# Softmax-weighted values brought into channel order through a scratch in HBM, in place of transposes

### What is the reference?

```python
h = _ada_norm(x, cond, ln1_g, ln1_b, ada1_w, ada1_b)
q, k, v = (_split_heads(h @ w + b) for w, b in ((wq, bq), (wk, bk), (wv, bv)))
q, k = _apply_rotary(q, sin, cos), _apply_rotary(k, sin, cos)
attn = softmax(where(mask, q @ k.T / sqrt(HD), -inf))
out = (attn @ v).transpose(0, 2, 1, 3).reshape(B, S, H)
x = x + out @ wo + bo
h = _ada_norm(x, cond, ln2_g, ln2_b, ada2_w, ada2_b)
x = x + gelu(h @ ff_w1 + ff_b1) @ ff_w2 + ff_b2
```

### What does the change do?

The mixed rows are no longer transposed. SP writes `oT` to a scratch in HBM in two halves and reads back the 16 channel rows of each head, so that `on` has channels on partitions. The sums of all 16 heads go from `oT` into a 128x32 tile, VectorE inverts them there, SP writes them to a second scratch and reads them back repeated over the 16 channels of each head (`rbc`). VectorE multiplies the two (128x512) into `onf`. `mix_affine` goes: the value bias times wo is added once to the output bias, by two matmuls in the setup. In VectorE's order `invert` stands where the first `normalise` stood, the one `normalise` behind the mean and variance, and `on_upper` behind `maxima(s, 6)`, which came after it before. The three PSUM banks `mb` are shared by fewer uses.

```diff
-        rec = sb("rec", [P, NT, NH])
-        on = sb("on", [P, NT, D])
+        sums = sb("sums", [P, NH * SEQ // P])
+        rsum = sb("rsum", [P, NH * SEQ // P])
+        on = sb("on", [P, KD, SEQ])
+        rbc = sb("rbc", [P, KD, SEQ])
         onf = sb("onf", [P, KD, SEQ])
         onT = sb("onT", [P, 2, KD, SEQ], F32R)
 
+
+        mixed = nc.dram_tensor("mixed", (2, QUADS, P, SEQ), F32, kind="Internal").ap()
+        rsums = nc.dram_tensor("rsums", (2, NH, SEQ), F32, kind="Internal").ap()
...
+            def put_mixed(n, par, c):
+
+                if live(n):
+                    wait(sp, ot_ready, 4 * n + 2 * c + 2)
+                    sp.dma_start(mixed[par, 2 * c:2 * c + 2].rearrange("g p n -> p g n"),
+                                 oT[:, par, 2 * c:2 * c + 2, :]).then_inc(mix_put[c], 16)
+                    for g in (2 * c, 2 * c + 1):
+                        sp.dma_start(sums[32 * g:32 * g + 32, :], oT[HD:P:VW, par, g, :]).then_inc(sums_in, 16)
+
+            def get_mixed(n, par, c):
+
+                if live(n):
+                    wait(sp, mix_put[c], 16 * (n + 1))
+                    wait(sp, on_f, n)
+                    rows = mixed[par, 2 * c:2 * c + 2].rearrange("g (j r) n -> (g j) r n", r=VW)
+                    sp.dma_start(on[:, c, :], rows[:, 0:HD, :]).then_inc(mix_in[c], 16)
+
+            def put_rsum(n, par):
+
+                if live(n):
+                    wait(sp, rsum_ready, n + 1)
+                    sp.dma_start(rsums[par].rearrange("h (k n) -> (h k) n", k=8), rsum[:]).then_inc(rsum_put, 16)
+
+            def get_rsum(n, par):
+
+                if live(n):
+                    wait(sp, rsum_put, 16 * (n + 1))
+                    for c in range(KD):
+                        rows = rsums[par, 8 * c:8 * c + 8].rearrange("h (o n) -> h o n", o=1)
+                        sp.dma_start(rbc[:, c, :], rows.to_broadcast([8, HD, SEQ])).then_inc(rsum_in, 16)
+
             def iteration(b, par, hb):
+                put_mixed(b - 1, 1 - par, 1)
                 if live(b):
                     wait(sp, mrow_ready, 2 * b + 2)
                     maxima_to_stacks(par, 1)
+                get_mixed(b - 1, 1 - par, 1)
                 if live(b) and live(b + 4):
                     wait(sp, x_loaded[par], (hb + 2) * 16)
                     load_x(b + 4, par)
+                put_rsum(b - 1, 1 - par)
+                get_rsum(b - 1, 1 - par)
                 if live(b + 1):
                     wait(sp, mrow_ready, 2 * b + 3)
                     maxima_to_stacks(1 - par, 0)
+                put_mixed(b, par, 0)
+                get_mixed(b, par, 0)
 
             pipeline(sp, iteration)
+            put_mixed(NB - 1, 1, 1)
+            get_mixed(NB - 1, 1, 1)
+            put_rsum(NB - 1, 1)
+            get_rsum(NB - 1, 1)
...
-            def mix_affine(n):
-
-                if live(n):
-                    wait(act, ont_done, n + 1)
-                    wait(act, ont_ready, n)
-                    for k in range(KD):
-                        a = nc.scalar.activation(onf[:, k, :], bank(U_ONT)[:, k * SEQ:(k + 1) * SEQ], ACT.Identity,
-                                                 bias=vec[:, V_BV + k:V_BV + k + 1])
-                    a.then_inc(on_f, 1)
...
+                step(v.tensor_copy(bv_cols, vec[:, V_BV:V_BV + KD].rearrange("p (k o) -> p k o", o=1).to_broadcast([P, KD, P])))
...
-            def normalise(n, t):
-
-                if live(n):
-                    src = bank(U_BT[t])[:].rearrange("p (h e) -> p h e", e=VW)
-                    wait(dve, bt_done, 2 * n + t + 1)
-                    v.reciprocal(rec[:, t, :], src[:, :, HD]).then_inc(rec_ready, 1)
-                    wait(dve, rec_ready, 2 * n + t + 1)
-                    wait(dve, ont_done, n)
-                    v.tensor_tensor(on[:, t, :].rearrange("p (h e) -> p h e", e=HD), src[:, :, 0:HD],
-                                    rec[:, t, :].rearrange("p (h o) -> p h o", o=1).to_broadcast([P, NH, HD]),
-                                    ALU.mult).then_inc(on_ready, 1)
+            def invert(n):
+
+                if live(n):
+                    wait(dve, sums_in, 16 * QUADS * (n + 1))
+                    wait(dve, rsum_put, 16 * n)
+                    v.reciprocal(rsum[:], sums[:]).then_inc(rsum_ready, 1)
+
+            def normalise(n):
+
+                if live(n):
+                    for c in range(KD):
+                        wait(dve, mix_in[c], 16 * (n + 1))
+                    wait(dve, rsum_in, 16 * KD * (n + 1))
+                    wait(dve, ont_ready, n)
+                    v.tensor_tensor(onf[:], on[:], rbc[:], ALU.mult).then_inc(on_f, 1)
 
             def on_upper(n):
...
                 rotate(f, 0)
                 maxima(s, 3)
-                normalise(b - 1, 0)
+                invert(b - 1)
                 if last(b):
                     h2_upper(0, 0)
                 rotate(f, 1)
                 maxima(s, 4)
-                normalise(b - 1, 1)
                 maxima_row(s, 0)
...
                         a = v.bn_aggr(mv[:, t, :], bn[:, t, :])
                     a.then_inc(mv_ready, 1)
+                normalise(b - 1)
+                maxima(s, 6)
                 on_upper(b - 1)
                 if last(b):
                     norm2(1)
-                maxima(s, 6)
...
             pipeline(dve, iteration)
             h2_upper(1, 1)
             residual(NB - 2)
-            normalise(NB - 1, 0)
-            normalise(NB - 1, 1)
+            invert(NB - 1)
             dve.wait_ge(s2_done, 8 * NB)
             g_upper(0, 0, 0)
             g_upper(0, 0, 1)
+            normalise(NB - 1)
             on_upper(NB - 1)
             g_upper(0, 0, 2)
             g_upper(0, 0, 3)
...
-                        mm(s1[:, 0].rearrange("p t n -> p (t n)"), ones_r[:], brow_r[:, R_O:R_N]).then_inc(pe_setup, 1)
+                        rows = s1[:, 0].rearrange("p t n -> p (t n)")
+                        mm(rows, ones_r[:], brow_r[:, R_O:R_N], True, False)
+                        for k in range(KD):
+                            a = mm(rows[:, 0:D], bv_cols[:, k, :], wo_raw[:, k, :], False, k == KD - 1)
+                        a.then_inc(pe_setup, 1)
...
-            def mix_back(b, n, par, t):
-                if live(n):
-                    wait(pe, ot_ready, 4 * n + 4)
-                    bank_free(pe, b, U_BT[t])
-                    for g in range(QUADS):
-                        a = nc.tensor.transpose(bank(U_BT[t])[:, g * P:(g + 1) * P], oT[:, par, g, t * P:(t + 1) * P], ident[:])
-                    a.then_inc(bt_done, 1)
-
-            def mix_t(b, n):
-                if live(n):
-                    wait(pe, on_ready, 2 * n + 2)
-                    bank_free(pe, b, U_ONT)
-                    for k in range(KD):
-                        for t in range(NT):
-                            a = nc.tensor.transpose(bank(U_ONT)[:, k * SEQ + t * P:k * SEQ + (t + 1) * P],
-                                                    on[:, t, k * P:(k + 1) * P], ident[:])
-                    a.then_inc(ont_done, 1)
...
                 rows_ab(b, l)
                 project_qk(b, f, par, 0)
-                mix_back(b, b - 1, odd, 0)
                 attend(3)
                 project_qk(b, f, par, 1)
-                mix_back(b, b - 1, odd, 1)
                 attend(4)
                 maxima_t(b, s, 0)
                 project_v(b, s, odd)
                 attend(5)
-                mix_t(b, b - 1)
                 stack(b, f, 0, 0)
                 stack(b, f, 0, 1)
                 attend(6)
...
-                        if i == 0:
-                            pe.wait_ge(on_f, NB)
-                        elif i == 1:
+                        if i == 1:
                             project_out(NB, NB - 1)
                         elif i == 2:
                             pe.wait_ge(x2_ready, NB)
...
             mix(NB - 1, 1, 3)
             ff1(0, 0, 2)
-            pe.wait_ge(h2_f, 2)
-            mix_back(NB, NB - 1, 1, 0)
-            mix_back(NB, NB - 1, 1, 1)
             ff1(0, 0, 3)
-            mix_t(NB, NB - 1)
             feed_forward(pe, ff_iteration)
```

More of the change, by code:

```diff
@@ L61 @@
 SETUP_AFF = SETUP_EMB + 4
-SETUP_ALL = SETUP_AFF + 5
+SETUP_ALL = SETUP_AFF + 6
 PE_CT, PE_SUM, PE_EMB, PE_ADA, PE_BIAS = 1, 2, 3, 4, 5
@@ L142, in build @@
         c16, cq16 = on[0:NB, 0, :], on[0:NB, 1, :]
+        bv_cols = onf[:].rearrange("p k n -> p (k n)")[:, 0:KD * P].rearrange("p (k n) -> p k n", k=KD)
         emb, emb_h = xh[0:48].rearrange("p t n -> p (t n)"), onT[0:48, 0].rearrange("p k n -> p (k n)")
@@ L183, in build @@
         v_done, v_ready, vmask_ready = sem("v_done"), sem("v_ready"), sem("vmask_ready")
-        bt_done, rec_ready, on_ready, ont_done, on_f, on_hi, ont_ready = (
-            sem(n) for n in ("bt_done", "rec_ready", "on_ready", "ont_done", "on_f", "on_hi", "ont_ready"))
+        mix_put = [sem("mix_put0"), sem("mix_put1")]
```

(16 more changed lines are left out.)

### What did one profiled run look like?

One profiled execution on the slowest core, in us unless ns is written; L12 is line 12 of the kernel. 1 busy time (PEld: TensorE's weight loads), 2 busy tenths in 40 slices (PEclk: granted clock), 3 DMA queues, 4 the chain that ended last, 5 costly groups with the idle time before them and its releaser, 6 DMA issues.

```text
span 634.6 us, 14570 instructions
## 1 busy us (share of the span) xinstructions
PE 584.4 (92%) x5145; PEld 479.5 (76%) x5145; DVE 441.7 (70%) x788; ACT 360.4 (57%) x678; POOL 350.4 (55%) x435
## 2 busy tenths in 40 slices
PE   2358899999999999999999999969999999999997
PEld 2135567777777777777777777647999999999997
DVE  8656888888888888888888887763555554554531
ACT  1124677777787687687787786656333334334331
POOL 5644645455455455455355354042877767767764
PEclk9777999999999999999999999979999999999999
DMA  8300000000000000000000000000000000000000
GB/s 273 110 1 1 3 18 19 19 3 19 18 1 18 17 1 18 17 1 18 17 1 18 2 2 3 2 2 2 1 34 18 18 33 17 17 33 17 17 34 34
DMA packets 12869, 14.13 MB, mean 22 GB/s; under 512 B 1634, under 2 KB 11506, under 8 KB 12836
## 3 DMA queue, kind: packets, MB, share of 16 engines
q1 hardware_dynamic: 12836, 13.69, 6.5%
HBM read 9.23 MB, written 4.19 MB: 21 GB/s over the span
## 4 chain that ended last, share of the span: by engine, by line
PE 51%; issue 20%; POOL 16%; DVE 9%; ACT 3%; POOLq 0%; DVEq 0%; DMA 0%; ACTq 0%
PE mb L910 24%; PE s L910 18%; PE po L910 3%; POOL tok L416 3%; PE mb L991 3%; POOL tok L417 3%; POOL onT L351 2%; POOL qk L393 2%; DVE nmax L721 2%; DVE rot L738 1%; POOL X L380 1%; ACT hf L621 1%; PE mb L1124 1%; POOL rstd L428 1%; ACT prob L497 1%
## 5 line engine op out<-in xcount | busy, mean ns | idle before, releaser
L497 ACT ACTIVATE prob<-s 128x1024 f32<-128x1024 f32 x128 | 132.8, 1038 | 57.8 <-PE s L910 57.8
L721 DVE TENSOR_REDUCE nmax<-s 128x4 f32<-128x1024 f32 x128 | 156.1, 1220 | 12.1 <-PE s L910 11.8
L910 PE MATMUL s<-hT,tok 128*128 128x256 f32 x768 | 103.6, 284 | 0.0
L910 PEld LDWEIGHTS s<-hT,tok 128*128 128x128 f32 x768 | 96.2, 191 | 1.0 <-issue 0.8
L910 PE MATMUL mb<-w,qst 128*128 128x256 f32 x512 | 94.9, 282 | 0.8 <-POOL kst L462 0.8
L910 PE MATMUL mb<-wqkv,hT 128*128 128x512 f32 (+1 forms) x384 | 81.6, 355 | 2.2 <-POOL hT L372 1.1
L393 POOL TENSOR_TENSOR qk<-rot 128x512 f32<-128x512 f32 x32 | 41.2, 1287 | 72.1 <-DVE rot L738 72.1
L910 PEld LDWEIGHTS mb<-w,qst 128*128 128x128 f32 x512 | 79.0, 189 | 1.2 <-issue 1.0
L991 PE MATMUL mb<-ident,tok 128*128 128x128 f32 x512 | 71.1, 283 | 6.3 <-POOL tok L418 5.2
L991 PEld LDWEIGHTS mb<-ident,tok 128*128 128x128 f32 x512 | 57.0, 144 | 22.6 <-issue 11.8
L910 PE MATMUL mb<-w,kst 128*128 128x256 f32 x256 | 72.3, 282 | 0.0
(11 more groups left out here) (138 smaller groups left out, 1028.9 us busy)
## 6 DMA issues: line engine op xcount, KB each, us to landing
X<-in_x SPq DMA_DIRECT2D x16, 256.0 KB, 2.7
out<-rot SPq DMA_DIRECT2D x16, 256.0 KB, 2.1
prob<-in_ada SPq DMA_DIRECT2D x2, 512.0 KB, 5.9
oT<-in_w SPq DMA_DIRECT2D x1, 1024.0 KB, 9.0
w_raw<-in_w SPq DMA_DIRECT2D x1, 1024.0 KB, 7.2
qst<-mrow SPq DMA_DIRECT2D x64, 4.0 KB
rot<-in_wqkv SPq DMA_DIRECT2D x1, 768.0 KB, 6.0
prob<-in_wproj_t SPq DMA_DIRECT2D x1, 512.0 KB, 3.7
```

The costliest lines, as they stand in the source:

```text
L497: nc.scalar.activation(prob[:, (p // 2) % 2, 2 * (p % 2):2 * (p % 2) + 2].rearrange("p j t n -> p (j t n)"), s2[:].rearrange("p j t n -> p ...
L721: v.tensor_reduce(dst[:, 8 * u:8 * u + 2, :, i:i + 1], s1[:], AX.X, ALU.max, negate=True).then_inc(maxed, 1)
L910: return nc.tensor.matmul(o, lhs, rhs, start=start, stop=stop, skip_group_check=True)
```

### How fast was the old version?

| what | value |
|---|---|
| time, median of 3 (range) | 637.24 us (637.15 to 639.01) |
| profiled execution's span | 634.6 us |
| busy share: PE / DVE / ACT / POOL | 92% / 70% / 57% / 55% |
| in 200 to 296 us of the span (96 us): PE / DVE / ACT / POOL busy | 94.35 / 81.05 / 71.05 / 49.32 us, granted clock 1.00 |
| one steady batch, from one start of `mix_back(t=0)` to the next | 219.14 to 242.49 us: 23.35 us |
| `mix_back(t=0)`: 4 transposes; start of the next matmul | 242.49; 243.02 us |
| `maxima`, mean of 128 | 1220 ns |
| VectorE's waits for the value projection in those 96 us | 2.7 us, 4 times |

### Did it help?

The kernel now needs 0.66% more time.

The kernel after takes 642.54 us (median of 11, 640.41 to 644.68) beside 638.49 us for the kernel before (median of 11, 636.23 to 639.28): ratio 1.0066, 95% interval 1.0049 to 1.0083, slower by about 4 us. The profiled executions span 640.7 and 634.6 us; that of before is one of its shorter ones, so the two traces lie 6.1 us apart.

A forecast was written before the change was run, and what follows sets the result against it. It took a loop through VectorE, 23.35 us a steady iteration, to bound attention, though TensorE looks like the limit. 637.2 - 5 (batches) + 2.5 (end and setup) gave near 635 us, range 626 to 646.

The forecast's parts named there:

- a loss of 1.0 us: Steady batch, behind mean and variance: product and maxima(s, 6) precede the upper cast, so GpSimd's lower half begins 1.0 us later.
- The loop: Attention's steady iteration of 23.35 us turns on a loop through VectorE, GpSimd's lower half, output projection, transposes and hT.
- 1.35 us less: Ahead of maxima(s, 5): 1.1 us less VectorE work, up to 0.3 us less waiting for the value projection, each batch.
- 12 transposes lie beside the loop.: Attention batches: the 12 removed transposes, 1.5 us a batch, lie beside the loop and mostly become TensorE idle time.
- The sum for a batch: Each of 15 attention batches: net 0.35 us less, 5 us in all.
- The round trip as the strongest way to slower: Every batch: the sums' trip through HBM lands about 0.8 us late, giving 647 us; slower overall had chance 0.31.
- The end: End of attention: three landings in a row, 2.1 to 2.7 us each, before the last product, cost about 2 us.
- The setup: Setup ahead of the batches: the folded bias adds about 0.5 us.

### Why was the prediction wrong?

It forecast 635 us, a little faster; measured were 642.54 us against 638.49, slower by 0.66% (0.49 to 0.83%). In each steady batch it set a loss of 1.0 us against a saving of 1.35 us; the loss was 1.19 and the saving only 0.88 us.

**The main cause.** The change moved the upper cast of the normalised values behind a reduction of row maxima (1.22 us) on VectorE, and this cast is on a loop that every batch passes: mean and variance, cast, GpSimd's lower half, output projection, transposes, hT (VectorE's cast of the next batch's transposed input), the next batch's maxima. A steady batch went from 23.55 to 23.86 us. With the cast put back ahead of that reduction, and all transfers kept, it takes 23.20 us and the changed kernel 634.58 us, 0.9947 of the time before; with the cast moved alone, in the old kernel, that one gets slower to 1.0104. The second cause is the end of attention, which takes 4.1 us longer: there the sums' way through HBM has nothing to hide behind, and TensorE, idle for 2.44 us ahead of the last output projection, then ran at a lower clock (granted 0.50 from 455 to 457 us). With other work ordered ahead of that wait 3.6 of the 4.1 us come back, and the changed kernel falls from 1.0066 to 1.0011. Both causes came with the change, and order alone mends them, with all transfers kept, but for the last 0.5 us of the end.

Point by point:

- *The loop.* The prediction named the loop through VectorE and GpSimd rightly, though TensorE was busy in 94 of 96 us. From the aggregation of the variance to the next hT it counted 1.0 us more a batch; the traces show 1.19 (7.30 in place of 6.11 us): the lower half starts 1.09 us later, and takes 1.36 in place of 1.28 us.
- *The step that failed* is the other half, "1.35 us less" between hT and the variance, worked out from VectorE's instructions (two reciprocals and two products gone, one reciprocal more: 1.1 us) and up to 0.3 us less waiting for the value projection. Measured are 0.88 us less, and the wait did not shrink: it grew from 0.68 to 0.83 us (means of four batches). In that stretch VectorE ends in a wait for TensorE's value projection, and TensorE's timeline has no wait there. So what VectorE saves counts for nothing: with the reciprocal of the sums moved into a time in which VectorE stood idle, a batch stays at 23.86 us. What counts is what left TensorE: with eight transposes put back there a batch takes 0.76 us more.
- *"12 transposes lie beside the loop."* True for the four behind the value projection: with four transposes put back there in the changed kernel a batch still takes 23.86 us. Not true for the eight ahead of it: with eight put back a batch takes 24.62 us and the kernel 1.0257 of the time before.
- *The sum for a batch* was -1.35 + 1.0 = -0.35 us, and is -0.88 + 1.19 = +0.31 by the two traces. That the kernel with the cast put back has -0.35 us a batch (23.20 against 23.55) is a coincidence: there it is -0.88 and +0.53. And there were twelve steady batches, not 15.
- *The 0.53 us that stay* with the cast in its old place are on GpSimd, by the trace: its two operations on two columns, `var` and `rstd`, take 0.63 and 0.88 us beside VectorE's product and cast, before 0.28 and 0.70. Where VectorE does the reduction at that moment (the old kernel with the cast moved), `var` takes 0.20 us. The transfers do not explain it by themselves: `ss`, an addition on two columns as well, takes 0.20 us in the same batches of the changed kernel, beside a reduction. No run took the product away, so this part is read and not tested. The Trainium skill has a rule that fits, on its page "SBUF — State Buffer", section "SBUF: two separate sides": VectorE and GpSimd share a pair of ports as an exclusive lock, which a VectorE instruction with two SBUF inputs takes against a GpSimd one that reads SBUF. The trace agrees: `var` ends at 231.62 us, after the product at 231.56.
- *The round trip as the strongest way to slower* (647 us by a wait in every batch) did not come. VectorE waits for the broadcast three times in the whole execution, 11.7 us in sum: 0.44 us in the first of the twelve steady batches, and 5.97 and 5.32 us in the last two of all.
- *The end* was forecast at 2 us and cost 4.1. The three landings in a row took 2.3, 2.3 and 3.6 us, from issue to the next step, 8.2 us together; by the forecast's 2.1 to 2.7 us each they would be 6.3 to 8.1. What it did not name is that two of VectorE's four upper casts of the first feed-forward batch, and GpSimd's lower halves to them, stood behind that wait, and that TensorE's clock would fall: about 1.5 us of the 4.1, by estimate (eighteen matmuls took 3.88 us, and 2.42 us in the kernel with the later order).
- *A term that was missing*: in the last two batches of attention, where no further batch is prepared, the kernel after gains 2.6 us by the two traces, and four other kernels with the transfers 1.6 to 2.8. No run takes that apart.
- *The setup* was forecast at 0.5 us. The two traces are 0.42 us apart at the first steady batch, but kernels with one and the same setup reach that mark up to 2.0 us apart, so no run here shows that term.

### What carries over to other kernels?

When an engine's in-order program is changed, what moves behind what is worth as much as what goes: an instruction that releases another engine belongs ahead of one that only has to be done by then, and a batch's loop shows which is which. In a stretch that ends in a wait for another engine, count what is taken from that engine and not from the waiting one. A round trip through HBM that the steady batches hide costs its full length where the pipeline drains, so order the next stage's work ahead of the wait; the Trainium skill says the same of any transfer (page "DMA: Bandwidth & Descriptors", section "Rules for kernel authors": issue early, compute, wait late), and here it was worth 3.5 us.

### What did the runs show of the hardware?

GpSimd's `var`, an addition on two columns, took 0.20 us beside a VectorE reduction from PSUM, 0.28 beside a cast of 512 columns and 0.63 beside a product of two SBUF tiles of 512 columns; `rstd`, a power on two columns, took 0.70 beside a reduction and 0.88 beside a cast. The 17 MB of added traffic, over five times the rate of before in the steady batches (56 in place of 10 GB/s), held up no engine there but for one wait of 0.44 us: four of the kernels with it have steady batches of 23.86 us, the one with the earlier cast 23.20 and the one with eight more transposes 24.62. And waits at a drain can cost TensorE twice: behind idle times of 2.01 and 2.44 us its granted clock was 0.50 (1.2 GHz) from 455 to 457 us, and the twelve matmuls that began at 453.85 took 2.47 us where they took 1.70 at a granted clock of 1.00.
